# Operand distances of the 256-column products set to 48, 60, 68, 72 and 80 bytes modulo 512

**Trace summary.** One profiled execution on the slowest core, in us unless ns is written; L12 is line 12 of the kernel. 1 busy time (PEld: TensorE's weight loads), 2 busy tenths in 40 slices (PEclk: granted clock), 3 DMA queues, 4 the chain that ended last, 5 costly groups with the idle time before them and its releaser, 6 DMA issues. The chain is left out here.

```text
span 1217.6 us, 24617 instructions
## 1 busy us (share of the span) xinstructions
PE 1176.8 (97%) x8389; PEld 1095.4 (90%) x8389; DVE 892.7 (73%) x2638; ACT 665.2 (55%) x1857; POOL 86.3 (7%) x111
## 2 busy tenths in 40 slices
PE   6999999999999999999999998899999999999996
PEld 6999999999999999999999997688888888888874
DVE  5776676676676676676676886778878788888876
ACT  5765665665665665665665664444444444444432
POOL 3000000000000000000000000210121111010000
PEclk9999999999999999999999998799999999999997
DMA  4131101101101101101101002000101011010001
GB/s 170 40 124 36 34 0 34 34 0 34 34 0 34 34 0 34 34 0 34 34 0 35 26 10 66 22 18 18 36 18 36 21 31 51 17 35 18 18 18 35
DMA packets 35259, 38.89 MB, mean 32 GB/s; under 512 B 2064, under 2 KB 30864, under 8 KB 35216
## 3 DMA queue, kind: packets, MB, share of 16 engines
q1 hardware_dynamic: 35216, 38.35, 9.5%
HBM read 25.76 MB, written 12.58 MB: 31 GB/s over the span
## 5 line engine op out<-in xcount | busy, mean ns | idle before, releaser
L617 ACT ACTIVATE attn_prob<-attn_neg_s,attn_neg_max 128x128 f32<-128x128 f32 x512 | 198.7, 390 | 118.6 <-DVE attn_neg_max L762 118.6
L96 PE MATMUL bank<-x1t_in,split_area 128*128 128x256 f32 x1920 | 245.9, 284 | 9.2 <-DVE split_area L738 7.5
L96 PEld LDWEIGHTS bank<-x1t_in,split_area 128*128 128x128 f32 x1920 | 233.0, 190 | 9.8 <-issue 9.4
L96 PE MATMUL bank<-attn_wo_sb,attn_o_sb 128*128 128x256 f32 x1536 | 192.1, 282 | 0.0
L96 PEld LDWEIGHTS bank<-attn_wo_sb,attn_o_sb 128*128 128x128 f32 x1536 | 183.9, 190 | 0.1
L1341 ACT ACTIVATE ffn_parts<-raw 128x512 fp32r<-128x512 f32 (+1 forms) x144 | 91.2, 633 | 166.7 <-DVE raw L1427 162.1
L738 DVE TENSOR_TENSOR turned<-bank,turned 128x512 fp32r<-128x512 f32 x128 | 82.4, 686 | 98.3 <-ACT turned L603 98.2
L603 ACT ACTIVATE turned<-bank 128x512 fp32r<-128x512 f32 x128 | 69.8, 595 | 128.6 <-PE bank L494 128.5
L483 PE MATMUL bank<-attn_kt,attn_q_sb 128*128 128x128 f32 x1024 | 125.0, 275 | 0.7 <-ACT attn_q_sb L625 0.7
L483 PEld LDWEIGHTS bank<-attn_kt,attn_q_sb 128*128 128x128 f32 x1024 | 119.4, 192 | 1.0 <-ACT attn_q_sb L625 0.9
L1389 DVE TENSOR_TENSOR ffn_parts<-raw,ffn_parts 128x512 fp32r<-128x512 f32 (+1 forms) x144 | 100.4, 699 | 20.8 <-ACT ffn_parts L1341 19.2
(11 more groups left out here) (157 smaller groups left out, 1794.8 us busy)
## 6 DMA issues: line engine op xcount, KB each, us to landing
attn_xt_raw<-x_t SPq DMA_DIRECT2D x16, 256.0 KB, 2.7
attn_x_res<-x SPq DMA_DIRECT2D x16, 256.0 KB, 2.9
x_dram<-x_cur SPq DMA_DIRECT2D x16, 256.0 KB, 3.0
x1t_dram<-x1t_cur SPq DMA_DIRECT2D x16, 256.0 KB, 2.1
x1t_in<-x1t_dram SPq DMA_DIRECT2D x8, 512.0 KB, 3.6
ffn_x_res<-x_dram SPq DMA_DIRECT2D x8, 512.0 KB, 3.8
out<-ffn_summed SPq DMA_DIRECT2D x7, 512.0 KB, 3.1
raw<-wq SPq DMA_DIRECT2D x4, 512.0 KB, 8.4
```

Source lines behind the costliest of these rows:

```text
L96: last = eng.matmul(out, stationary(a, c), moving(b, c), start=start and m == 0, stop=stop and m == n - 1, skip_group_check=True)
L617: last = act.activation(out, src, ACT.Exp, bias=neg_max[:, n:n + 1], scale=-1.0, accum_out=row_sum[:, n:n + 1])
```

**Timings so far.**

| what | value |
|---|---|
| time, median of three | 1216.32 us (1216.07 to 1216.94) |
| the profiled execution: time, span | 1219.35 us, 1217.6 us |
| mean granted TensorE clock | 0.985 of full speed |
| PE busy, matmuls | 1176.8 us (97%), x8389 |
| PEld busy | 1095.4 us (90%), x8389 |
| DVE busy, ACT busy | 892.7 us (73%), 665.2 us (55%) |
| x1t_in with split_area (query and key projection), 256 columns | x1920 |
| attn_wo_sb with attn_o_sb (output projection), 256 columns | x1536 |
| turned with attn_v_sb (product with the values), 256 columns | x768 |
| split_area with ffn_parts (`down`), 256 columns | x480, and x32 and x32 for the last chunk |
| split_area with ffn_y_parts (`fold`), 256 columns | x96 |

**Reference program.**

```python
# x: (4, 1024, 256); 16 heads of 128, 4 key/value heads, windows of 64
q, k, v = x @ Wq, x @ Wk, x @ Wv
scores = einsum('bnqhrd,bnkhd->bnhrqk', q, kcat) * scale   # each block of 64 sees itself and the one before
attn = softmax(where(allowed, scores, NEG))
x = layernorm(x + einsum('bnhrqk,bnkhd->bnqhrd', attn, vcat) @ Wo)
# 8 experts with low-rank additions, the 2 best by x @ gate_w.T, weights softmaxed over the sequence
for e in range(8):
    h_e = silu(xt @ w_up.T + 2 * (xt @ up_A[e].T @ up_B[e].T)) * (xt @ w_gate.T + 2 * (xt @ gate_A[e].T @ gate_B[e].T))
    mixed_h += c[:, None] * h_e
    lora_down += 2 * ((c[:, None] * h_e) @ down_A[e].T @ down_B[e].T)
x = layernorm(x + mixed_h @ w_down.T + lora_down)
```

**Change tried.** The constants of `apart` get other values, and `apart` can now shift by less than 32 bytes: the fillers take the whole multiples of 32, and the rest is a shift of the view inside a buffer that is 8 elements larger. The total room is the same as before. Of the distance from the start of the stationary operand to the start of the moving one, modulo 512, the change makes: projections (X) 320 to 80, values (V) 384 to 72, output projection (O) 448 to 48, `down` 224 to 68, `fold` (Y) 416 to 60. The query buffer's shift (Q) stays.

```diff
-APART_X, APART_V, APART_Q, APART_O, APART_DOWN, APART_Y = 320, 128, 192, 64, 224, 96
+APART_X, APART_V, APART_Q, APART_O, APART_DOWN, APART_Y = 80, 440, 192, 464, 68, 452
 
 def apart(place, name, shape, dt, shift):
 
-    if shift:
-        place(name + "_before", [P, shift // 4])
-    buffer = place(name, shape, dt)
-    if shift:
-        place(name + "_behind", [P, (LINE - shift) // 4])
-    return buffer
+    whole, rest = shift // 32 * 32, shift % 32
+    size = math.prod(shape[1:])
+    place(name + "_before", [P, whole // 4])
+    flat = place(name, [P, size + 8], dt)[:, rest // 4:rest // 4 + size]
+    place(name + "_behind", [P, (LINE - whole) // 4 - 8])
+    if len(shape) == 3:
+        return flat.rearrange("p (a b) -> p a b", a=shape[1])
+    if len(shape) == 4:
+        return flat.rearrange("p (a b c) -> p a b c", a=shape[1], b=shape[2])
+    return flat.rearrange("p (a b c d n) -> p a b c d n", a=shape[1], b=shape[2], c=shape[3], d=shape[4])
```

More of the change, by code:

```diff
@@ L11 @@
+import math
 from contextlib import ExitStack
```

**Predicted.** TensorE alone was taken to bound the attention phase. Gains of 28, 9, 12 and 5 us sum to 54 us (1162 us); about two thirds, 36 us, was taken, giving 1180 us, range 1155 to 1225 us.

**Effect.** New time over old: 1.0038, so close to no change.

The changed kernel takes 1220.76 us (median of six runs, 1219.46 to 1222.84) against 1216.51 us for the kernel before in the same comparison: the ratio is 1.0038, with a 95% interval of 1.0025 to 1.0051. It is slower by about 4.3 us; 1180 us was forecast. The time lies inside the stated range of 1155 to 1225 us only because that range reached above the time before; the kernel moved the other way than forecast.

The account below looks back on a forecast made before the run.

Parts of the forecast that it names:

- TensorE sets the pace of the attention phase: Attention phase: TensorE alone is the limit, busy 200.00 of 200 us against 138.44 for DVE, so matmul spacing becomes time.
- The pace falls steadily as the distance grows towards 512: 256-column products and values: time from matmul start to start drops about 0.054 ns per byte of operand distance.
- a foot near 107 ns: Changed products: the line continues past the wrap at 512, so distances of 48 to 80 bytes step near 107 ns.
- the 36 us to win: Whole kernel: gain forecast, about two thirds of the full 54 us, as a stall independent of distance may remain.
- the projections' 28 us: Attention projections: gain of 15 ns on each of 1920 matmuls, 28 us.
- the output projection's 12 us: Attention output projection: gain of 7.5 ns on each of 1536 matmuls, 12 us.
- the values' 9 us: Attention product with the values: gain of 11 ns on each of 768 matmuls, 9 us.
- the 5 us of the expert phase: Expert phase: gain of some 5 us, kept small because that phase has waits of its own.
- The floor taken from the score matmuls, 106.3 ns: Attention scores: 16 matmuls in 1.70 us, 106.3 ns each, taken to show the engine can step that fast.
- The sawtooth: Changed products: rival, small distances at the stall's top, near 135 ns, about 1290 us; slower by over 0.2% had chance 0.25.

**Why the prediction was wrong.**

**The main cause.** The distance of the query and key projections, moved from 320 to 80 bytes, costs the time. A steady attention group, one of the sixteen groups of 256 tokens once they repeat, took 45.667 us and takes 45.900 us in the changed kernel. With that one distance put back it takes 45.713 us, the share of the projections falls from 14.573 back to 14.374 us (14.375 before), and the ratio to the kernel before is 0.9988 (0.9971 to 1.0005); with that one distance changed alone a group takes 45.947 us and the ratio is 1.0027 (1.0012 to 1.0042). Most of the loss is one series in five (a series is the 24 matmuls of one projection in a row): after its first step it stepped at 113 ns and now alternates around 120 ns, 2.97 to 3.12 us. What is left, +0.088 us a group in the output projection and -0.043 us in the values, nearly cancels.

**TensorE sets the pace of the attention phase: right.** It is busy for 200.00 of 200 us in both kernels, and a group that got 0.233 us longer gives 3.7 us in sixteen groups, of the 4.3 us measured; the other 0.6 us is not accounted for.

**"The pace falls steadily as the distance grows towards 512": this step failed.** The prediction put one mean of one series for each of four distances on a line: 121.7 ns at 320 (projections), 118.3 at 384 (product with the values), 114.6 at 448 (output projection) and 126.7 at 224 (down projection). It took the line on past 512 to a foot near 107 ns. The means held two things that do not follow the size of the distance. The projections and the down projection each begin with a long step, 205 and 219 ns in these series; without it they go at (2.92 - 0.205) / 23 = 118.0 and (1.52 - 0.219) / 11 = 118.3 ns. And the output projection was read from one of its two 113 ns series in a group of four; the other two go at 117 to 118 ns with the same operands at the same distance. These two rows of the kernel before, a few microseconds apart, would have shown it:

```profile
296.06 3.08 PE L96 MATMUL bank<-attn_wo_sb,attn_o_sb 128*128 128x256 f32 x24
...
305.89 2.91 PE L96 MATMUL bank<-attn_wo_sb,attn_o_sb 128*128 128x256 f32 x24
```

Taken over the whole run, first and last steps left out, the median step was 117 ns at 224, 118 at 320, 119 at 384 and 116 at 448, where half of the output projection's series were at 113. That is no steady fall, and at 48 to 80 bytes there was no foot near 107 ns and nothing of the 36 us to win. Of the terms of the sum, the projections' 28 us became a loss of 3.2 us (16 times 0.198), the output projection's 12 us a loss of 1.4 us, the values' 9 us a gain of 0.7 us, and the 5 us of the expert phase did not come: a group there moved from 54.54 to 54.50 us.

**The floor taken from the score matmuls, 106.3 ns: not shown for these products.** They have 128 columns and a plain float32 form. And 106.3 ns is no step of theirs either: one series steps at 111 to 112 ns, and only the last gap, 30 or 31 ns to the next product, brings its mean down. The shortest steady step that a 256-column product showed in any of the seven kernels is 113 ns. The Trainium skill, TensorE: Matmul & The Clock Gate, section Back-to-back issue gap, gives N/2.4 + 2.5 ns for a single matmul's gap at full clock, 109 ns at 256 columns as an estimate from the page, and says that in a stream of weight loads and matmuls both set the spacing. No run here shows which of the two sets it; no steady series got down to that estimate.

**The sawtooth, a stall that starts anew at distance zero, named as the strongest way to the other side at about 1290 us: wrong as well.** It put small distances near 135 ns. In the steady groups no distance tried gives more than 120.8 ns on average in the output projection or 122.4 in the projections, first steps counted in, and no step within a series, between its first and its last, is above 125 ns.

**What the runs put in its place.** A series falls into one of a few steady rhythms: 113 ns flat, 117 to 118 ns flat, or a pattern between 115 and 125 ns with a mean of 117 to 120. With 64 bytes for all products only the 117 to 118 ns rhythm is left in the steady groups, and a group takes 45.893 us; three single series elsewhere in that run still step at 113. With the old distances 16 bytes further, no multiple of 32, the patterns come and the 113 ns series go: 46.153 us. Over all seven kernels the 113 ns rhythm of a 256-column product occurs at distances of 64, 320 and 448 only, and in no series whose distance is off a multiple of 32; 224, 384 and 416, multiples of 32 as well, did not show it either. With the old distances kept and both operands of the attention phase's 256-column products moved by 48 bytes, so that they start off a multiple of 32, 113 ns series stay and a group takes 45.627 us: it is the distance that brings the loss, not a start off a multiple of 32. The shares of the products still moved by +0.058, -0.083 and +0.029 us, so the addresses are not without effect. The Trainium skill, TensorE: Matmul & The Clock Gate, section Step-by-step: what each phase is for, tells of two independent read ports, one for the moving operand and one for the weights. If that were all, the distance could not matter; the measurement decides here: with the projections' distance alone changed from 320 to 80 their share went from 14.375 to 14.683 us a group.

**What stays open.** Why some distances allow the 113 ns rhythm and others do not, and what chooses between two rhythms at one distance. With the projections alone at 80 bytes their share rose by 0.308 us a group, not 0.198 as with all distances changed, and the output projection, at its old distance, took 11.20 and 11.39 us in alternate groups. So what ran before a series has a part in it; nothing tried isolates that.

**What to carry to other kernels.**

Before a trend is drawn through the paces of a few series, look at every series of one product at one setting: where the same operands at the same distance show 113 and 118 ns in one group, a difference of 4 ns between two settings is no trend yet. Take the first step of a series (about 200 ns here) and the gap to the next series out of the mean. And compare the period of a steady loop rather than single rows or spans: it repeated to within 0.001 us from group to group in most of these kernels (with the projections alone at 80 bytes it went to and fro between two values), and showed 0.2 us where the spans, with the clock dropping at other places, showed little of it (1217.6 and 1218.3 us, where the timed runs lay 4.3 us apart).

**What the runs showed of the hardware.**

In a series of 256-column matmuls, each with a weight load of its own, the next weight load starts 2 to 5 ns after the start of the matmul before it and takes about 188 ns in the trace; the next matmul starts 110 or 111 ns after that load in the 113 ns rhythm and mostly 114 to 116 ns after it in the 117 to 118 ns one. The rhythm is very regular: 23 steps of 113 or 114 ns in a row. The distance between the two operands of a product, modulo 512 bytes, has a part in which rhythms occur (113 ns was seen at 64, 320 and 448 bytes and at no distance off a multiple of 32), and 16 bytes of it (320 to 336, 384 to 368, 448 to 432, and so on) cost 46.153 - 45.667 = 0.49 us a group, about 1%.
